# Layer norms with a power on GpSimd in place of a square root and a reciprocal, and the LSTM's h turned by plain matmuls

## The edit

ScalarE now copies the variance plus epsilon from PSUM (Identity with a bias) where it took the square root, and the step is called var_kept. GpSimd waits for that step and raises the tile to the power -1/2 in place, against a broadcast column of -0.5; the step is called rstd. VectorE's reciprocal is gone, and its multiply waits for rstd. The powers stand in GpSimd's program in the order shown: the encoder's eight behind the centring of the weights, the decoder's eight behind the last h of the LSTM. In the LSTM, h is turned by four plain matmuls with the identity, each from 64 columns of h into 64 partitions, in place of two transposes. The remaining hunks rename steps and drop calls in the same way.

```diff
@@ -102,20 +102,20 @@
         return it * self.count + (shift * self.count + self.names.index(name) + 1 + self.start)
 
 
-TOK_STEPS = ("embed addpos coord coordb sq2 proj man mul add mean center square var sqrt recip norm affine "
+TOK_STEPS = ("embed addpos coord coordb sq2 proj man mul add mean center square var var_kept rstd norm affine "
              "out store")
-GRU_STEPS = ("mean center square var sqrt recip norm pref fbias prei ibias preh hbias relu abs exp ln soft "
+GRU_STEPS = ("mean center square var var_kept rstd norm pref fbias prei ibias preh hbias relu abs exp ln soft "
              "diff gates gh ready")
-FIN_STEPS = "mean center square var sqrt recip norm"
+FIN_STEPS = "mean center square var var_kept rstd norm"
 ROUTE_STEPS = "logits bias max shift exp sum recip weight turned kept0 kept1"
-ENC_STEPS = "w1 relu w2 bias square var sqrt recip norm affine"
+ENC_STEPS = "w1 relu w2 bias square var var_kept rstd norm affine"
 
 PAIR_STEPS = "scores max shift exp turn0 turned0 turn1 turned1"
 SUM_STEPS = "pv recip norm"
 
 
 DEC_STEPS = ("mhi mlo s1 srelu shi slo t1 trelu thi tlo s2 sig t2 tanh gate ghi glo d1 drelu dhi dlo route kept "
-             "d2 bias square var sqrt recip norm weigh add")
+             "d2 bias square var var_kept rstd norm weigh add")
 
 
 def projections():
...
@@ -174,7 +174,7 @@
         vbd = sb("vbd", [P, BC * 8 * 32])
         cell = sb("cell", [P, DF])
         hstep = sb("hstep", [P, DF])
-        eps = sb("eps", [P, 1])
+        eps = sb("eps", [P, 2])
         bias = sb("bias", [P, 4 * DF])
         rowsum = sb("rowsum", [P, 6])
         enc_fixed = sb("enc_fixed", [P, 10])
...
@@ -650,7 +650,9 @@
                     def turn_h():
                         pe.wait_ge(h_new, e * T + t + 1)
                         for k in (0, 1):
-                            turned = pe.transpose(ps[:, 4, k * P:(k + 1) * P], hstep[:, k * P:(k + 1) * P], ident)
+                            for h in (0, 1):
+                                at = k * P + 64 * h
+                                turned = mm(ps[64 * h:64 * h + 64, 4, k * P:(k + 1) * P], hstep[:, at:at + 64], ident)
                         turned.then_inc(h_turned, 1)
 
                     if last_step:
...
@@ -719,12 +721,8 @@
             def ts(o, i, a, b, op0, op1=None):
                 return V.tensor_scalar(o, i, a, b, op0, op1) if op1 else V.tensor_scalar(o, i, a, None, op0)
 
-            def recip(st, it, s, rs):
-                dve.wait_ge(st[s].sem, st[s].after(it, "sqrt"))
-                V.reciprocal(rs, rs).then_inc(st[s].sem, 1)
-
             def norm(st, it, s, x, rs, k, o=None):
-                dve.wait_ge(st[s].sem, st[s].after(it, "recip"))
+                dve.wait_ge(st[s].sem, st[s].after(it, "rstd"))
                 x3 = x.rearrange("p (k n) -> p k n", k=k)
                 V.tensor_tensor(x3 if o is None else o, x3, rs.unsqueeze(1).broadcast_to([P, k, CH]),
                                 ALU.mult).then_inc(st[s].sem, 1)
...
@@ -858,7 +853,6 @@
             with dve.Fori(0, E) as e:
 
                 def normalise(c):
-                    recip(en, e, c, enc_x[c][1])
                     norm(en, e, c, enc_x[c][0], enc_x[c][1], 2)
 
                 for c in range(STREAMS + 1):
...
@@ -978,8 +972,7 @@
                 def tail(c):
 
                     x, rs, w = dec_x[c]
-                    recip(de, e, c, rs)
-                    dve.wait_ge(de[c].sem, de[c].after(e, "recip"))
+                    dve.wait_ge(de[c].sem, de[c].after(e, "rstd"))
                     V.scalar_tensor_tensor(out=x, in0=x, scalar=dec["g"], in1=rs, op0=ALU.mult,
                                            op1=ALU.mult).then_inc(de[c].sem, 1)
                     dve.wait_ge(de[c].sem, de[c].after(e, "norm"))
...
@@ -1040,7 +1033,7 @@
 
             def deviation(st, it, s, rs, b, scale=1.0):
                 act.wait_ge(st[s].sem, st[s].after(it, "var"))
-                A(rs, bank(b), ACT.Sqrt, bias=eps[:, 0:1], scale=scale).then_inc(st[s].sem, 1)
+                A(rs, bank(b), ID, bias=eps[:, 0:1], scale=scale).then_inc(st[s].sem, 1)
 
             def evac(st, it, s, need, o, bias, func=ID):
 
...
@@ -1268,12 +1261,28 @@
 
         @block.gpsimd
         def _(pool):
-            G.memset(eps[:, :], EPS).then_inc(eps_set, 1)
+            G.memset(eps[:, 0:1], EPS).then_inc(eps_set, 1)
+            G.memset(eps[:, 1:2], -0.5).then_inc(eps_set, 1)
+            pool.wait_ge(eps_set, 2)
+
+            def rstd(st, it, s, rs, hold=False):
+
+                pool.wait_ge(st[s].sem, st[s].after(it, "var_kept"))
+                if hold:
+                    held(pool)
+                G.tensor_tensor(rs, rs, eps[:, 1:2].broadcast_to([P, CH]), ALU.pow).then_inc(st[s].sem, 1)
+
+            for c in S8:
+                rstd(tk, 0, c, tok_space[c % 4][2])
+            for s in S8:
+                rstd(gr, 0, s, gru_space[s][2])
             for s in S8:
 
                 x, sq, rs, ph, pf, re = gru_space[s]
                 pool.wait_ge(gr[s].sem, gr[s].after(0, "ln"))
                 G.tensor_tensor(re, re, pf, ALU.add).then_inc(gr[s].sem, 1)
+            for s in S8:
+                rstd(fi, 0, s, fin_space[s][1])
             with pool.Fori(0, E) as e:
 
 
...
@@ -1299,6 +1308,8 @@
                                 ALU.subtract).then_inc(enc_prep, 1)
 
                 for c in S8:
+                    rstd(en, e, c, enc_x[c][1], hold=True)
+                for c in S8:
                     pool.wait_ge(en[c].sem, en[c].before(e, 1))
                 held(pool)
 
...
@@ -1335,6 +1346,8 @@
                 turn(T - 1, 0)
                 save(T - 2)
                 save(T - 1)
+                for c in S8:
+                    rstd(de, e, c, dec_x[c][1], hold=True)
 
 
 def pack(inputs, names):
```

More of the change, by code:

```diff
@@ L485, in _ @@
                 pe.wait_ge(enc_in, e * 16 + 16)
-                pe.wait_ge(de[7].sem, de[7].after(e, "sqrt", -1))
+                pe.wait_ge(de[7].sem, de[7].after(e, "var_kept", -1))
                 held(pe)
@@ L500, in _ @@
                         if i == 0:
-                            pe.wait_ge(de[c + STREAMS].sem, de[c + STREAMS].after(e, "sqrt", -1))
+                            pe.wait_ge(de[c + STREAMS].sem, de[c + STREAMS].after(e, "var_kept", -1))
                             if s == 3:
@@ L504, in _ @@
                         else:
-                            pe.wait_ge(en[c - STREAMS].sem, en[c - STREAMS].after(e, "sqrt"))
+                            pe.wait_ge(en[c - STREAMS].sem, en[c - STREAMS].after(e, "var_kept"))
                         product(en, c, enc["w1"], 0, lambda j: xn[:, chunk(c)], 1)
@@ L593, in weigh @@
                     last.then_inc(st.sem, 1)
-                pe.wait_ge(en[7].sem, en[7].after(e, "sqrt"))
+                pe.wait_ge(en[7].sem, en[7].after(e, "var_kept"))
                 for x in PROJECTIONS[:6]:
@@ L598, in _ @@
                 for c in range(STREAMS, NCH - 1):
-                    pe.wait_ge(en[c].sem, en[c].after(e, "sqrt"))
+                    pe.wait_ge(en[c].sem, en[c].after(e, "var_kept"))
                 for u in range(SCORE_SLOTS):
@@ L690, in _ @@
                             if name == "s1" and i:
-                                pe.wait_ge(de[c - STREAMS].sem, de[c - STREAMS].after(e, "sqrt"))
+                                pe.wait_ge(de[c - STREAMS].sem, de[c - STREAMS].after(e, "var_kept"))
                             elif name == "s1" and s == 3:
@@ L776, in _ @@
                 for s, c in part:
-                    recip(tk, 0, c, tok_space[s][2])
                     norm(tk, 0, c, tok_space[s][0], tok_space[s][2], 1)
@@ L784, in gru_norm @@
             def gru_norm(s):
-                recip(gr, 0, s, gru_space[s][2])
                 norm(gr, 0, s, gru_space[s][0], gru_space[s][2], 1)
@@ L835, in _ @@
             for s in S8:
-                recip(fi, 0, s, fin_space[s][1])
                 norm(fi, 0, s, xn[:, chunk(s)], fin_space[s][1], 1)
```

## What the kernel has to compute

```python
def _ln(x, g, b):
    m = x.mean(-1, keepdims=True)
    v = ((x - m) ** 2).mean(-1, keepdims=True)
    return (x - m) * lax.rsqrt(v + EPS) * g + b

def step(carry, xt):                      # LSTM, 49 steps, both directions
    h, c = carry
    zg = xt @ Wi + h @ Wh + b
    i, f, g, o = jnp.split(zg, 4, axis=-1)
    c = jax.nn.sigmoid(f) * c + jax.nn.sigmoid(i) * jnp.tanh(g)
    h = jax.nn.sigmoid(o) * jnp.tanh(c)
    return ((h, c), h)

def _expert(x, p):
    h = _ln(jax.nn.relu(x @ ew1 + eb1) @ ew2 + eb2, eg, ebeta)
    ...                                   # 16-head attention on h, output projection
    hf = _lstm_dir(h, wif, whf, bf)
    hb = _lstm_dir(h[:, ::-1], wibk, whbk, bbk)[:, ::-1]
    mem = jnp.concatenate([hf, hb], axis=-1)
    g = jax.nn.sigmoid(...) * jnp.tanh(...)
    return _ln(jax.nn.relu(g @ dw1 + db1) @ dw2 + db2, dg, dbeta)

h = tok(x)                                # has a layer norm of its own
h = h + recurrence(_layernorm(h))
h = h + experts(_layernorm(h))            # sum over 4 experts, weighed by the router
```

## The kernel as it stood

| | |
|---|---|
| median of 3 runs | 3354.88 us (3352.18 to 3356.29) |
| the profiled execution | 3356.21 us, its span 3353.4 us |
| TensorE matmuls (PE) busy | 3116.5 us, 93% of the span |
| VectorE (DVE) busy | 1838.7 us, 55% |
| ScalarE (ACT) busy | 1427.5 us, 43% |
| GpSimd (POOL) busy | 312.7 us, 9%, 841 instructions |
| chain that ended last | PE 86%, DVE 7%, ACT 5%, issue 1% |

### Its profile

The page is one execution under the profiler, slowest core; times in us unless marked ns, Lnnn a source line. Parts: engine busy times, 40 slices in busy tenths (PEclk is TensorE's granted clock), DMA queues, the critical chain, the costliest instruction groups (busy, mean ns, idle before and its releaser), DMA issues.

```text
span 3353.4 us, 59279 instructions
## 1 busy us (share of the span) xinstructions
PE 3116.5 (93%) x22704; PEld 1671.3 (50%) x22704; DVE 1838.7 (55%) x2669; ACT 1427.5 (43%) x2752; POOL 312.7 (9%) x841
## 2 busy tenths in 40 slices
PE   8539999999998999999999999999999998999996
PEld 4225653333795553333696553333497563333396
DVE  3675764444366774444356774444455775444445
ACT  2636542222466552222356653222356653222354
POOL 0010001111100001111100001111200000111100
PEclk9759999999998999999999999999999999999998
DMA  3001000000001001000001001000001000000000
GB/s 142 0 7 51 3 30 14 0 0 0 1 1 58 3 2 42 0 0 0 0 1 57 2 3 42 0 0 0 0 1 58 2 2 25 0 0 0 0 1 20
DMA packets 6881, 47.49 MB, mean 14 GB/s; under 512 B 672, under 2 KB 1320, under 8 KB 5032
## 3 DMA queue, kind: packets, MB, share of 16 engines
q1 hardware_dynamic: 6696, 44.85, 3.4%
HBM read 43.24 MB, written 1.61 MB: 13 GB/s over the span
## 4 chain that ended last, share of the span: by engine, by line
PE 86%; DVE 7%; ACT 5%; issue 1%; DMA 0%; POOL 0%; SPq 0%; POOLq 0%; DVEq 0%; ACTq 0%
PE ps L385 80%; PE ps L571 4%; DVE memory L724 2%; PE ps L653 2%; DVE memory L878 1%; DVE memory L729 1%; ACT memory L1049 0%; ACT memory L1188 0%; ACT hidden L1121 0%; DVE memory L895 0%; DVE memory L891 0%; ACT L1043 0%; ACT memory L1043 0%; ACT memory L1144 0%; DMA mixed<-in_patches 0%
## 5 line engine op out<-in xcount | busy, mean ns | idle before, releaser
L385 PE MATMUL ps<-lstm_sb,hidden 128*64 128x512 f32 x6272 | 1389.1, 595 | 6.7 <-POOL hidden L1320 6.7
L385 PEld LDWEIGHTS ps<-lstm_sb,hidden 128*64 128x64 f32 x6272 | 433.0, 136 | 824.9 <-issue 750.2
L1210 ACT ACTIVATE hidden<-ps 128x512 f32<-128x512 f32 x196 | 117.0, 597 | 729.6 <-PE ps L385 729.6
L936 DVE TENSOR_TENSOR cell<-cell,hidden 128x256 f32<-128x256 f32 x196 | 83.3, 425 | 342.7 <-ACT hidden L1210 342.7
L878 DVE RECIPROCAL memory<-ps 128x196 f32<-128x196 f32 x128 | 176.9, 1382 | 149.6 <-PE ps L385 148.8
L924 DVE COPY ps<-bias 128x1024 f32<-128x1024 f32 x200 | 243.1, 1217 | 0.0
L385 PE MATMUL ps<-lstm_sb_rounded,hidden_rounded 128*128 128x392 f32 x768 | 230.1, 348 | 2.2 <-ACT memory L1043 2.2
L385 PE MATMUL ps<-hidden,enc_sb 128*128 128x392 f32 x512 | 200.6, 520 | 15.9 <-ACT vbd L1167 12.8
L938 DVE TENSOR_TENSOR hidden<-hidden 128x256 f32<-128x256 f32 x196 | 83.3, 425 | 211.1 <-ACT hidden L1212 211.1
L385 PE MATMUL ps<-mixed_rounded,hidden_rounded 128*128 128x392 f32 x576 | 176.5, 372 | 22.7 <-DVE memory_rounded L976 17.9
L1314 POOL COPY memory<-hidden 128x128 f32 (+1 forms) x196 | 80.8, 412 | 1210.3 <-DVE hidden L949 1210.3
(11 more groups left out here) (254 smaller groups left out, 4409.6 us busy)
## 6 DMA issues: line engine op xcount, KB each, us to landing
lstm_sb<-in_lstmw SPq DMA_DIRECT2D x4, 4096.0 KB, 12.8
dec_sb<-in_decw SPq DMA_DIRECT2D x4, 1926.5 KB, 7.0
memory<-in_patches SPq DMA_DIRECT2D x4, 1568.0 KB, 14.9
enc_sb<-in_encw SPq DMA_DIRECT2D x4, 1416.0 KB, 10.8
mixed<-in_patches SPq DMA_DIRECT2D x4, 784.0 KB, 16.0
bias<-in_lstmb SPq DMA_DIRECT2D x4, 512.0 KB, 13.5
out<-acc SPq DMA_DIRECT2D x1, 1568.0 KB, 5.1
lstm_sb<-in_tokw SPq DMA_DIRECT2D x1, 676.5 KB
```

Source lines behind the costliest of these rows:

```text
L385: return pe.matmul(o, l, r, start=start, stop=stop, **kw)
L936: V.tensor_tensor(cell[:, :], cell[:, :], gate[:, DF:2 * DF], ALU.mult).then_inc(c_new, 1)
L1210: A(gate[:, 0:2 * DF], ps[:, 2 * par, :], ACT.Sigmoid).then_inc(gates, 1)
```

## Measured

The edit cost 154.0% of the run time.

The changed kernel takes 8522.44 us (median of 4 runs, 8518.92 to 8525.87) against 3355.59 us before (median of 4, 3352.18 to 3358.92). The ratio is 2.540, with a 95% interval of 2.537 to 2.544: slower by 5167 us.

A forecast was written before the change was run, and what follows sets the result against it. TensorE was taken to bound the kernel, except in the layer norms and the LSTM's short turn, where waits hand over to VectorE. Terms +11, +25, +17, 0, -9 and +10 made +54 us: 3410 us, range 3270 to 3550.

The forecast's parts named there:

- break-even near 3 us: Length of one GpSimd power at which the change would neither gain nor lose; faster had chance 0.41, slower 0.52.
- the price of the power: Layer norms: one serial GpSimd power estimated at 4 us, from GpSimd's copy (1.26 us floor) and VectorE's reciprocal ratio.
- The slope: Whole kernel: every further microsecond of the power is worth about 56 us.
- the 24 of the first stages: Norms of the first stages: 4 us each in place of about 3.2, +17 us after table loads.
- the final four: Final four tails: 17.7 us before, 17.8 after, so 0.
- The weights behind the powers: Encoder's second weights: GpSimd centres them only after four powers, 1039.5 against 1031.20; +8 us, three times, +25.
- The encoder's second half: Reciprocals to GpSimd's clear take 15.8 us; four powers, a norm and an affine 18.6; +2.8, four times, +11.
- The 3280 us named for a power of 1.5 us: Strongest way to faster: power near GpSimd's copy pace; encoder, first stages and tail shrink, weights ready in time.
- The turn of h: LSTM step: four plain products need 0.43 us against 0.37, weight load matches neighbours; +0.05 us a step, 196 steps, +10.

## Looking back

### Why the prediction was wrong

Forecast were 3410 us in a range of 3270 to 3550, with slower as the likelier side. Measured are 8522 us. The side was right, the size was not. The side rested on an estimate of 4 us for the power against a break-even near 3 us, and that estimate had no measurement under it, so with a chance of 0.52 put on slower the right side is little more than luck.

**The cause of the outcome.** GpSimd's power takes 62.84 us for a tile of 128x392, 88 times, and every one stands on the path that sets the end: 5530 us of new serial work against a loss of 5167 us. It is more than the loss because some other work runs beside the powers (TensorE was busy for 36 of 376 us of one expert's encoder) and because the reciprocals and table loads are gone. With a multiplication in the very same instruction, the rest of the changed kernel untouched, the kernel took 3284.9 us, 2.1% less than before. With the power on half the columns each took 31.6 us and the kernel 5778.7 us: from there to full width it is 87.9 us for each microsecond of the power, the count of all 88. With the changed norms and the transposes put back it took 8556.2 us, so the plain matmuls have no part in the loss. So the operator is the cost, at 0.159 us a column, and neither the hand-over to GpSimd nor its order.

**The failed step: the price of the power.** No row showed one. The prediction took GpSimd's copy (412 ns for 128 elements a partition, so at least 1.26 us for 392), multiplied by something below the factor of four that a reciprocal costs VectorE over a plain pass, and called 4 us its estimate. Measured are 62.84 us, 16 times as much, and about 75 times the multiplication's 0.84 us. The ratio of two operations on one engine says nothing about another operation on another engine. The range of 3270 to 3550 allowed the power only up to about 6.5 us, as if the estimate were a measurement. The Trainium skill, GPSIMD Engine Reference, section "3.1 Elementwise — side-by-side cycle accounting", has about 2.6 cycles an element for a plain two-input operation. The trace agrees for the multiplication: 838 ns for 392 columns are 2.14 ns a column, 2.6 cycles at the page's 1.2 GHz. By an estimate at the same clock of that page the power needs 191 cycles a column, so the plain rate was no guide to it.

**The slope.** The prediction had 56 us of kernel time for each microsecond of the power, which is the number of powers that its terms hold: the 24 of the first stages, four of each encoder, four ahead of the weights of three encoders, and the final four. Between 31.6 and 62.8 us of a power it was 87.9: there all 88 count. Between the multiplication (1.02 us on average) and 31.6 us it was 81.5 on average, so at short lengths some are hidden. By an estimate from these numbers 56 up to some 7 us and 87.9 from there on would give that average. The slope near 4 us itself was not measured, so the forecast slope is neither shown nor refuted.

**The weights behind the powers: right mechanism, term mis-sized with the power.** It was forecast that GpSimd centres the encoder's second weights only after the decoder's last four powers, at a cost of 8 us an expert. The trace shows just this wait: in the second expert TensorE was idle for 245.2 us before those products, released by the centring, which itself took 5.9 us (4.5 were allowed).

**The encoder's second half: wrong even for a cheap operation.** The prediction took the time from the first reciprocal to GpSimd's clear, 15.8 us, as set by VectorE, so that a cheap power would shorten it. With the multiplication it still took 15.5 us, because ScalarE's affines stand behind its copies of the first projections. Of the gain that a cheap operation brings (57 us over the kernel with the plain matmuls alone), 38 us came from before the first LSTM and 9 from the final tails. The 3280 us named for a power of 1.5 us lie close to the 3284.9 measured with an operation of 1 us; at 1 us the prediction's own slope would have given 3410 - 3 x 56 = 3242. That closeness is luck: the turn of h alone came out some 23 us below its term (next paragraph), so the norms with a cheap operation gained some 66 us less than the sum would have.

**The turn of h: wrong in sign.** Forecast was 0.05 us more a step, +10 us. With the plain matmuls alone the kernel took 3342.1 us against 3355.1, ratio 0.9964 (0.9951 to 0.9978). The turn itself does take longer, 0.49 us against 0.37. Two things were not counted. The gap ahead of it: the transpose's weight load started 0.17 us after h was written, that of the plain matmul, as wide as the gate products around it, 0.06 us after; this cancels the longer turn. And the gate products behind it: the first four took 1.94 us behind the transposes and 1.89 us behind the plain matmuls, and all gate products 1389.1 and 1379.3 us. A step went from 7.387 to 7.346 us, net -0.041 us. Whether the width of 64 columns or the plain mode in place of the transpose does this was not tried.

### What to carry to other kernels

An operation that no row of any trace at hand prices must be measured by itself before a serial chain is built on it; one run of one tile would have shown 62.8 us. Swapping only the operator in the slow instruction (power to multiplication, all else equal) tells in one run whether the operation or its place is at fault. Here it also shows that the place was worth 57 us: 3284.9 us against 3342.1 us with the plain matmuls alone. For a small product between larger ones, look at the gap ahead of its first weight load and at the products behind it as well as at its own length.

### What the runs showed of the hardware that was not expected

GpSimd's power is slow and steady: 62.83 to 62.86 us for 128x392 on all tiles, 31.60 to 31.63 us for 128x196. A multiplication in the same instruction takes 0.84 us where it runs undisturbed.

VectorE was slowed only at the start of a power, and no power differed from another by more than 0.03 us. The final tails of the changed kernel:

```profile
8263.96 251.25 POOL L1273 TENSOR_TENSOR memory<-memory,eps 128x392 f32<-128x392 f32 x4 [49.95 <-ACT memory L1036]
8326.83 1.20 DVE L976 SCALAR_TENSOR_TENSOR memory<-memory,dec_sb 128x392 f32<-128x392 f32 x1 [64.09 <-POOL memory L1273]
8328.06 0.63 DVE L979 SCALAR_TENSOR_TENSOR memory<-memory,dec_sb 128x392 f32<-128x392 f32 x1
8328.73 0.57 DVE L982 TENSOR_TENSOR acc<-acc,memory 128x392 f32<-128x392 f32 x1
...
8515.25 0.62 DVE L976 SCALAR_TENSOR_TENSOR memory<-memory,dec_sb 128x392 f32<-128x392 f32 x1 [60.34 <-POOL memory L1273]
```

The operation that starts 0.03 us after the next power takes 1.20 us, the one behind the last power 0.62; but the two between, with a power still running for 60 us, take 0.63 and 0.57, as they do alone. The 24 operations of the four decoders that start so all took 1.2 us. The Trainium skill, SBUF — State Buffer, section "🔬 SBUF: two separate sides", says that a VectorE operation with two SBUF inputs and a GpSimd operation contend for a port pair which whoever starts first holds for the whole instruction, the other fully blocked. This trace differs: under a GpSimd instruction of 62.8 us VectorE was held up by some 0.6 us and then ran at its own pace. The measurement decides. With the multiplication in place of the power both slowed each other: VectorE's plain 0.63 us became 1.09, GpSimd's 0.84 us up to 1.30.

TensorE's clock was low where TensorE waited. In the second expert's encoder, with TensorE busy for 36 of 376 us (3410 to 3786), the granted clock was 0.55 on average, near the lower of its two levels (1.2 and 2.4 GHz); within the LSTM (4100 to 4400 us), with TensorE busy throughout, it was 1.00. TensorE's busy time rose only from 3116.5 to 3181.7 us, so this cost little beside the waits themselves. The same stretch of a decoder took 50.0 us at a granted clock of 0.92 and 53.0 us at 0.86 within one run.
